# First attention of a two-layer kernel: scores in 32-row array tiles, and O^T without VectorE

**Profile.** One profiled execution on the slowest core, in us unless ns is written; L12 is line 12 of the kernel. 1 busy time (PEld: TensorE's weight loads), 2 busy tenths in 40 slices (PEclk: granted clock), 3 DMA queues, 4 the chain that ended last, 5 costly groups with the idle time before them and its releaser, 6 DMA issues. The chain is left out here.

```text
span 782.3 us, 24404 instructions
## 1 busy us (share of the span) xinstructions
PE 653.4 (84%) x8474; PEld 545.4 (70%) x8474; DVE 608.0 (78%) x1908; ACT 521.8 (67%) x1170; POOL 484.5 (62%) x629
## 2 busy tenths in 40 slices
PE   0578977978878658899877879999999999999975
PEld 0457766766767445799856777888788788878853
DVE  6389999999999862486646778887888788878883
ACT  0679968868869226445433677778777877787763
POOL 3434446657657564354467887787778777876550
PEclk9999989889989859999997999999999999999985
DMA  6580001101110011455410001001100110010000
GB/s 168 163 295 29 22 21 35 42 28 42 35 31 19 22 39 33 116 144 156 130 34 15 16 22 30 23 23 29 30 23 22 30 29 23 22 30 21 7 9 18
DMA packets 52239, 39.67 MB, mean 51 GB/s; under 512 B 7192, under 2 KB 48792, under 8 KB 51736
## 3 DMA queue, kind: packets, MB, share of 16 engines
q1 hardware_dynamic: 35216, 24.07, 10.5%
q0 software_dynamic: 4096, 8.40, 3.5%
q10 hardware_dynamic: 12808, 5.65, 2.6%
HBM read 25.38 MB, written 12.71 MB: 49 GB/s over the span
## 5 line engine op out<-in xcount | busy, mean ns | idle before, releaser
L528 POOL TENSOR_TENSOR p_pr<-p_pr,p_rc 128x512 f32<-128x512 f32 x64 | 67.8, 1060 | 74.5 <-DVE p_rc L649 73.2
L481 ACT ACTIVATE p_qm<-ps_q,p_bqm,cst 128x128 f32<-128x128 f32 x256 | 92.9, 468 | 0.8
L1185 PEld LDWEIGHTS p_w<-l_wo,p_oT 128*128 128x128 f32 x512 | 67.7, 213 | 31.7 <-issue 22.6
L535 POOL DMA_INDIRECT slots_in<-p_x,idx_all x64 | 63.9, 998 | 31.8 <-DVE idx_all L635 16.9
L1185 PE MATMUL p_w<-l_wo,p_oT 128*128 128x128 f32 x512 | 73.0, 302 | 11.1 <-DVE p_y L1424 5.6
L1283 POOL DMA_INDIRECT p_gy<-slots_out,idx_all x64 | 67.5, 1055 | 19.9 <-issue 15.2
L341 PE MATMUL ps_s<-p_kb,p_qm 128*128 128x128 f32 x512 | 72.5, 303 | 0.0
L341 PEld LDWEIGHTS ps_s<-p_kb,p_qm 128*128 128x128 f32 x512 | 70.0, 219 | 0.0
L1334 DVE TENSOR_REDUCE p_mx<-p_s 128x8 f32<-128x512 f32 x64 | 43.8, 684 | 28.4 <-PE p_s L1125 28.4
L862 POOL COPY p_gus<-gu 128x256 f32 x80 | 34.0, 427 | 49.4 <-PE p_psg L878 39.8
L1142 PE MATMUL p_r<-p_xT,l_wq 128*128 128x128 f32 x512 | 63.0, 276 | 1.2 <-ACT p_xT L1240 0.7
(11 more groups left out here) (213 smaller groups left out, 1902.9 us busy)
## 6 DMA issues: line engine op xcount, KB each, us to landing
p_xe<-slots_in SPq DMA_DIRECT2D x80, 64.0 KB, 2.1
slots_out<-p_ye ACTq DMA_DIRECT2D x80, 64.0 KB, 2.0
p_cT<-in_ctx_twice SPq DMA_DIRECT2D x32, 128.0 KB, 2.0
x_all<-in_x SPq DMA_DIRECT2D x8, 256.0 KB, 6.1
out_x<-p_y SPq DMA_DIRECT2D x32, 64.0 KB, 1.6
p_cT<-in_ctx_turned SPq DMA_DIRECT2D x27, 64.0 KB, 1.9
slots_in<-p_zeros SPq DMA_DIRECT2D x1, 1024.0 KB, 5.1
gu<-in_L_ffn_gate_w SPq DMA_DIRECT2D x1, 1024.0 KB, 6.4
```

What stands on the lines that cost most here:

```text
L481: last = act.activation(qm[p][:, :, j, :], ps_q[:, 0, :].rearrange("p (b s) -> p b s", b=2), ACT.Identity, bias=bqm[:, j:j + 1], scale=mas ...
L528: g.tensor_tensor(probs, probs, rc[p][:, 8 * b:8 * b + 8].unsqueeze(2).broadcast_to([P, 8, S]), ALU.mult).then_inc(pr_done, 1)
L535: g.indirect_dma_start(xbuf, bass.IndirectOffsetOnAxis(ap=idx_all[:, t, k:k + 1], axis=0), x2[:, t, :], None, bounds_check=ZERO - 1, oob_i ...
L1185: last = pe.matmul(ps_w[:, 0:D], oT[p][:, c, :, :], wo[:, c, :], start=(c == 0), stop=(c == HP - 1))
```

**Old kernel.**

- time, median of 3: 783.84 us (783.4 to 784.05)
- profiled execution: 784.27 us, span 782.3 us
- whole span, busy: TensorE 84%, VectorE 78%, ScalarE 67%, GpSimd 62%
- 160 to 200 us (first attention), busy of 40 us: TensorE 30.54, VectorE 38.64, ScalarE 31.13, GpSimd 24.98
- the same, granted TensorE clock: 0.90 of full speed

**Computes.**

```python
x = x + L0_xattn(layernorm(x), ctx, ctx)   # 16 heads of 8; the change acts here
x = x + L0_ffn(layernorm(x))               # mixture of 16 experts, top 2, capacity
x = x + L1_xattn(layernorm(x), ctx, ctx)   # 16 heads of 64
x = x + L1_ffn(layernorm(x))               # quantized, 128 -> 512 -> 128

def L0_xattn(query, key, value):           # x: 64 batches of 64 tokens of 128, float32
    q, k, v = (heads(t @ W + b) for t, W, b in ...)       # [B, 16, 64, 8]
    attn = softmax(q @ k.T / sqrt(8))      # (all keys are inside the local window)
    return (attn @ v).merge_heads() @ Wo + bo
```

**Patch.** K is kept whole in `kT`, and Q in four masked copies instead of eight. A score product takes 32 rows and 64 columns of the array; 32 of them per tile, in two phases (`jp` = 0, 1), with the output product of tile t-2 and the transpose of `xln` for tile t+2 between the phases. V is laid out so that P V lands in O^T in natural order, and ScalarE copies it. The addition to x moves from turn t+1 to turn t+2, the later steps (X2, LOG, RANK, SCAT) move back by one turn, and `xln` is made three turns ahead instead of four. VectorE's turn now runs: maximum 0, statistics, subtract 0, the addition to x, maximum 1, `bn_stats`, subtract 1, then sums, inverses, `x2`, `vb` and `xln` as before. Setup (weights, masks, cleared buffers) follows.

```diff
-        X2, LOG, RANK, SCAT = -5, -6, -7, -10
-        BACK, AHEAD = 10, 4
+        X2, LOG, RANK, SCAT = -6, -7, -8, -11
+        BACK, AHEAD = 11, 3
+        ORDER = (0, 1)
...
@@ TensorE, turn
-                    for b in range(2):
-                        ge(pe, sub_done, 2 * t - 1 + b)
-                        for j in range(4):
-                            last = pe.matmul(ps_s[:, b, j, :, :], qm[p][:, b, 2 * j:2 * j + 2, :], kb[p][:, b, :, :], start=True, stop=True)
-                        last.then_inc(s_mm, 1)
+                    ge(pe, sub_done, 2 * t)
+                    for n in range(4):
+                        b, j, jp = n // 2, n % 2, 0
+                        for r, x in ((0, 0), (1, 1), (0, 1), (1, 0)):
+                            rows = slice(32 * (2 * r + jp), 32 * (2 * r + jp) + 32)
+                            ins = pe.matmul(ps_s[64 * x:64 * x + 64, r, b, jp, j, :], qm[p][rows, b, 2 * j + x, :], kT[p][rows, b, :], start=True, stop=True)
+                            if n == 3:
+                                ins.then_inc(s_half, 1)
+                if ts.has(-2):
+                    t, p = ts.at(-2)
+                    pe.wait_ge(oT_done, t + 1)
+                    ge(pe, x1_done, t)
+                    pe.matmul(ps_o[:, 256:256 + D], oT[p % 2][:, :], wo[:, :], start=True, stop=True).then_inc(ao_mm, 1)
+                if ts.has(2):
+                    t, p = ts.at(2)
+                    pe.wait_ge(xln_done, t + 1)
+                    ge(pe, x2T_done, t - 2 + LOG)
+                    pe.transpose(ps_x[:, 0, :], xln[p % 2][:, :], ident).then_inc(turned_x, 1)
+                if ts.has(0):
+                    t, p = ts.at(0)
+                    p %= 2
+                    pe.wait_ge(s_half, 4 * t + 4)
+                    for n in range(4):
+                        b, j, jp = n // 2, n % 2, 1
...
+                            if n == 3:
+                                ins.then_inc(s_mm, 1)
...
                     for b in range(2):
-                        pe.wait_ge(pT_done, 2 * t + 1 + b)
-                        for j in range(4):
-                            last = pe.matmul(ps_o[32 * j:32 * j + 32, b, :], vb[p][:, b, j, :, :], pT[p][:, b, j, :], start=True, stop=True)
-                    last.then_inc(o_mm, 1)
+                        for x in range(2):
+                            for q in range(4):
+                                ins = pe.matmul(ps_o[32 * q:32 * q + 32, S * b:S * b + S], vb[p][:, b, q, 40 * x:40 * x + 32],
+                                                pT[p][:, q // 2, 2 * b + q % 2, S * x:S * x + S], start=(x == 0), stop=(x == 1))
+                                if b == 1 and x == 1:
+                                    ins.then_inc(o_mm, 1)
...
-                if ts.has(-1):
-                    t, p = ts.at(-1)
-                    pe.wait_ge(oT_done, t + 1)
-                    pe.matmul(ps_o[:, 2, :], oT[p % 2][:, :, :], wo[:, :], start=True, stop=True).then_inc(ao_mm, 1)
-                if ts.has(3):
-                    t, p = ts.at(3)
-                    pe.wait_ge(xln_done, t + 1)
-                    ge(pe, x2T_done, t - 3 + LOG + 1)
-                    pe.transpose(ps_x[:, 0, :], xln[p % 2][:, :], ident).then_inc(turned_x, 1)
@@ ScalarE, turn (the copy of xln's transpose moves from the end to the start)
+                if ts.has(-1):
+                    t, p = ts.at(-1)
+                    act.wait_ge(o_mm, 4 * t + 4)
+                    ge(act, ao_mm, t - 1)
+                    act.activation(oT[p % 2][:, :], ps_o[:, 0:P], ACT.Copy).then_inc(oT_done, 1)
...
-                    for r in range(2):
-                        rows = slice(64 * r, 64 * r + 64)
-                        last = act.activation(kb[p][rows, :, r, :], ps_q[rows, 1, :].rearrange("p (b s) -> p b s", b=2), ACT.Identity, bias=bk[rows, :])
-                    last.then_inc(k_done, 1)
-                    for j in range(8):
+                    act.activation(kT[p][:, :, :].rearrange("p b s -> p (b s)"), ps_q[:, 1, :], ACT.Identity, bias=bk[:, :]).then_inc(k_done, 1)
+                    for j in range(4):
@@ VectorE, turn: start
+                    v.wait_ge(s_mm, 4 * t + 4)
                     ge(v, turned_p, 2 * t - 2)
-                    for r in range(2):
-                        v.wait_ge(s_mm, 2 * t + 1 + r)
...
-                    v.tensor_scalar(od[:, :, :], ps_o[:, 0:2, S:2 * S], odd, None, ALU.mult).then_inc(od_done, 1)
...
-                    v.scalar_tensor_tensor(oT[p % 2][:, :, :], ps_o[:, 0:2, 0:S], even, od[:, :, :], ALU.mult, ALU.add).then_inc(oT_done, 1)
@@ VectorE, turn: end
-                if ts.has(4):
-                    t, p = ts.at(4)
-                    v.wait_ge(rs_done, ts.lap(4) + 1)
+                if ts.has(3):
+                    t, p = ts.at(3)
+                    v.wait_ge(rs_done, ts.lap(3) + 1)
                     ge(v, turned_x, t - 1)
                     v.tensor_scalar(xln[p % 2][:, :], mid(x_all, t), mid(mv_all, t)[:, 0:1], mid1(rstd_all, t), ALU.subtract, ALU.mult).then_inc(xln_done, 1)
                 rank(ts, 7)
...
                 rank(ts, 8)
```

More of the change, by code:

```diff
@@ L40 @@
 C_MASK = 384
-C_EVEN, C_ODD = 392, 393
 C_IOTA = 394
@@ L206, in phase1 @@
         bq, bk = sb("p1_bq", [P, 1]), sb("p1_bk", [P, 1])
-        bqm = sb("p1_bqm", [P, 8])
-        bv, bo = sb("p1_bv", [P, D]), sb("p1_bo", [P, D])
+        bqm = sb("p1_bqm", [P, 4])
+        bv, bo = sb("p1_bv", [P, 2, D]), sb("p1_bo", [P, D])
         tri, ones = sb("p1_tri", [P, P], BF16), sb("p1_ones", [P, P], BF16)
@@ L215, in phase1 @@
         xT = [sb(f"p1_xT{i}", [D, P]) for i in range(2)]
-        kb = [sb(f"p1_kb{i}", [P, 2, 2, S]) for i in range(2)]
-        qm = [sb(f"p1_qm{i}", [P, 2, 8, S]) for i in range(2)]
-        pr = [sb(f"p1_pr{i}", [P, 2, 4, 2, S]) for i in range(2)]
+        kT = [sb(f"p1_kT{i}", [P, 2, S]) for i in range(2)]
+        qm = [sb(f"p1_qm{i}", [P, 2, 4, S]) for i in range(2)]
+        pr = [sb(f"p1_pr{i}", [P, 2, 2, 2, 2, S]) for i in range(2)]
         mx, sm, rc = ([sb(f"p1_{n}{i}", [P, 16]) for i in range(2)] for n in ("mx", "sm", "rc"))
         pT = [sb(f"p1_pT{i}", [P, 2, 4, P]) for i in range(2)]
-        vb = [sb(f"p1_vb{i}", [P, 2, 4, 2, 2 * D0]) for i in range(2)]
-        od = sb("p1_od", [P, 2, S])
-        oT = [sb(f"p1_oT{i}", [P, 2, S]) for i in range(2)]
+        vb = [sb(f"p1_vb{i}", [P, 2, 4, 96]) for i in range(2)]
+        oT = [sb(f"p1_oT{i}", [P, P]) for i in range(2)]
         x2 = sb("p1_x2", [P, NT, D])
@@ L271, in phase1 @@
         pre_ld, pre_mm, pre_done = sem("pre_ld"), sem("pre_mm"), sem("pre_done")
-        pre_ps = [ps_s[:, h, :, :, :].rearrange("p j h k -> p (j h k)") for h in range(2)] + [ps_p[:, h, :, :].rearrange("p j n -> p (j n)") for h in range(2)]
+        pre_ps = [ps_s[:, h, :, :, :, :].rearrange("p b i j k -> p (b i j k)") for h in range(2)] + [ps_p[:, h, :, :].rearrange("p j n -> p (j n)") for h in range(2)]
         PRE_SHARE = {}
@@ L306, in _ @@
         def _(pe):
-            pe.wait_ge(w_in, 192)
+            pe.wait_ge(w_in, 160)
             pe.wait_ge(cst_in, 16)
@@ L319, in pre_units @@
                     if part < 2:
-                        pe.wait_ge(sub_done, 2 * NT)
+                        pe.wait_ge(exp_done, 2 * NT)
                     else:
@@ L345, in turn @@
                     p %= 2
-                    for b in range(2):
-                        pe.wait_ge(pr_done, 2 * t + 1 + b)
-                        ge(pe, pT_done, 2 * t - 1 + b)
+                    for i, r in enumerate(ORDER):
+                        pe.wait_ge(pr_done, 2 * t + 1 + i)
+                        ge(pe, pT_done, 2 * t - 1 + i)
                         for j in range(4):
-                            last = pe.transpose(ps_p[:, b, j, :], pr[p][:, b, j, :, :], ident)
+                            last = pe.transpose(ps_p[:, r, j, :], pr[p][:, r, j // 2, j % 2, :, :], ident)
                         last.then_inc(turned_p, 1)
@@ L354, in turn @@
                     pe.wait_ge(x2_done, t + 1)
-                    pe.wait_ge(xT_done, (t + 3 - LOG) if not isinstance(t, int) else min(t + 3 - LOG, NT))
+                    pe.wait_ge(xT_done, min(t + 3 - LOG, NT))
                     pe.transpose(ps_x[:, 1, :], x2[:, t, :], ident).then_inc(turned_x2, 1)
@@ L369, in turn @@
                     pe.wait_ge(x2T_done, t + 1)
-                    pe.wait_ge(vb_done, (t + 1 - LOG) if not isinstance(t, int) else min(t + 1 - LOG, NT))
+                    pe.wait_ge(vb_done, min(t + 1 - LOG, NT))
                     if ts.full(LOG - 1):
@@ L426, in _ @@
         def _(act):
[L427 to L432, removed]
+            for dst, src in ((wq[:, :], w["wq"]), (wk[:, :], w["wk"]), (wv[:, :], w["wv"]), (wr[:, :], w["wr"]), (wo[:, :], w["wo"]), (bq[:, :], cols(w["bq"])),
+                             (bk[:, :], cols(w["bk"])), (bv[:, 0, :], spread(w["bv"])), (bv[:, 1, :], spread(w["bv"])), (bo[:, :], spread(w["bo"]))):
```

(153 more changed lines are left out.)

20 lines of the change are left out of this document (8 added, 12 removed).

**Predicted.** VectorE was taken to bound the first attention at 7.41 us per tile; net +0.2 to +0.3 us over 32 tiles, 6 to 10 us, plus 1 to 2 us at the end, less a little at the start, gave 790 us, range 776 to 801.

**After the run.** The kernel now needs 6.2% more time.

The changed kernel takes 832.69 us (median of 4, 828.79 to 837.39), against 783.94 us for the kernel before: ratio 1.062, 95% interval 1.056 to 1.068. It is 48.8 us slower. The profiled execution took 837.39 us, span 835.6 us; its last first maximum of the first attention starts at 308.85 us, where the kernel before had it at 262.48, so 46 us of the difference arise there.

A forecast was written before the change was run, and what follows sets the result against it.

The forecast's parts named there:

- The wait: First attention, turn start: VectorE's first maximum waits for the transpose of `xln` and the second score phase, about 1.0 us per turn.
- Its size at the full clock: VectorE's stand-still per turn: transpose 0.27 us, partly overlapped, scores 0.6, hand-overs and drain 0.2, about 1.0 us.
- The gain: First attention, per tile: 0.52 us from two instructions leaving VectorE, and some 0.2 us from ScalarE's shorter queue.
- the two instructions on O^T: VectorE, odd and even half of O^T, 342 and 348 ns: removing them is worth 2 x 0.26 = 0.52 us per tile.
- ScalarE's shorter queue: First attention: returns some 0.2 of the 0.27 us per tile in which VectorE idled.
- the prediction's own sum: First attention, per tile: 7.41 - 0.52 + 1.0 = 7.89 us, some 0.2 returned; net +0.2 to +0.3 us.
- The strongest way to the other side: Second phase and transpose far below 1 us, or covered by VectorE's tail: 0.6 us per tile back, 765 us; faster 0.22.

**Why the prediction was right in direction and far too small.**

The forecast was 790 us (776 to 801), slower; measured were 832.7 us against 783.9, 48.8 us slower. **The main cause is the order that the change gave TensorE and VectorE, about 30 us; a lower TensorE clock adds about 17 us.** With the transpose of `xln` put behind the second score phase, and nothing else changed, the kernel took 802.8 us (30 us back). With unread wide products on TensorE in addition, it took 786.4 us (another 16 us), 0.2% over the kernel before. The two add up whichever comes first: with wide filler alone and the order kept it took 815.5 us, 17 us back.

- **The wait was read rightly.** The prediction said that VectorE's last regular work of a turn, `xln`, would be transposed between the two score phases of the next, so that VectorE's first maximum must wait for the transpose and the second phase. In the trace after VectorE waits for the second phase ahead of its first maximum: 1.15 us at the full clock in a turn without router work (a plain turn), 49.2 us in all, where the kernel before had 1.0. With that order alone put into the kernel before, with its old products, the kernel took 819.9 us, 35 us more.
- **Its size at the full clock was nearly right.** 1.0 us was forecast (0.27 transpose, partly overlapped, 0.6 scores, 0.2 the rest); 1.15 was measured: 0.06 from the end of `xln` to the transpose, 0.26 to the phase, and 0.84 from its start to the maximum (0.69 of it the phase).
- **The gain was mis-sized.** 0.52 us per turn was to come back from the two instructions on O^T that leave VectorE, and 0.2 more from ScalarE's shorter queue, which set against 1.0 left +0.2 to +0.3 us per tile. With the order undone and the full clock, a plain turn took 6.07 us against 6.20: 0.13 us. The two LayerNorm outputs at the turn's end, `x2` and `xln`, got longer instead, 0.49 and 0.47 us against 0.30 and 0.34; counted to the start of the next instruction, 0.41 and 0.50 against 0.21 and 0.25, which is 0.45 us of the gain. So the net at the full clock was 7.19 - 6.20 = +0.99 us, 32 us over 32 turns, where 6 to 10 were forecast. With 0.13 us in the place of 0.72, the prediction's own sum would have given about 0.9 us per turn, 28 us in all and a time above its range.
- **The clock was missing from the sum.** The prediction took TensorE's durations at the clock of the kernel before (0.92 over 60 to 260 us). After, it was about 0.66. At 1.2 GHz a score phase takes 1.13 instead of 0.69 us, and a plain turn 9.25 instead of 7.19, for TensorE is then late by itself: in one such turn `xln` is done at 176.42 us, and TensorE turns to it only at 176.99. With the order undone the clock was still only 0.83 in the profiled execution, and 18 us stayed in the median.
- **The clock falls at a stand-still of TensorE in both kernels; with the small products it comes back late.** In the kernel before, TensorE stands still for about 3 us in a turn with router work; the clock falls there and is back 3 to 7 us later. In the changed kernel it falls about as often and stays low for up to 75 us: from 156.8 to 231.7 us TensorE was busy for 66.66 of 74.90 us at 0.50. TensorE's share of busy time does not explain this. In the kernel before with the new order alone it was busy for 141 of 200 us and the clock was 0.94. With the order undone and ten unread small products (32 rows, 64 columns) in each of two gaps, it was busy for 47.15 of 47.50 us and the clock stayed at 0.50 all the while; that kernel took 825 us at best. With three wide ones (128 rows and columns) in each gap, the clock was 0.957 over the whole execution and the time 786.4 us. That small products in the place of wide ones keep the clock low once it has fallen fits these runs. It is argued from them and not shown by itself: whether it is the scores or P V was not tried, nor what about the products counts, nor a kernel without the stand-stills. (Six small products in each gap, 796.4 us, decided nothing: they filled the gaps less than the wide ones did.)

The Trainium skill, page "TensorE: Matmul & The Clock Gate", Part 1, says that the clock is one of two rates, and is set by how busy the array has been. On the two rates this trace agrees (0.69 and 1.13 us for the same phase); on the second, busy time as the profile records it did not order the clocks of these runs (0.50 with TensorE busy for 47.15 of 47.50 us), and the measurement decides.

The strongest way to the other side (the transpose and the second phase covered, 765 us) did not happen. It would not have in this form: with the wait gone, the kernel is at 802.8 us with the clock as it falls, and at 786.4 with the clock held up.

**What to carry to other kernels.**

When work moves to another place in an engine's program, ask which engine's last work of a turn it waits for, and who waits for what stands behind it: one transpose between two score phases cost 30 us here, and moving it a few lines down gave it back. When wide products are cut into many small ones, TensorE's durations may not be taken over at the old clock: read the granted clock by stretch, look where it falls and how long it stays low, hold it against the duration of one and the same instruction (here 0.69 or 1.13 us for a score phase), and test it with unread products in the gaps, wide ones and small ones of the same length. An instruction that leaves a busy engine is worth what the turn gets shorter (0.13 us here), not its duration (0.69) and not the distance to the next start (0.52).

**What the runs showed of the hardware that was not expected.**

- TensorE, busy for 47.15 of 47.50 us with mostly small products, stayed at a granted clock of 0.50 all that time; busy for 141 of 200 us with wide products, it had 0.94.
- More work on TensorE made the kernel faster: four unread 128-row products per turn took the changed kernel from 832.7 to 815.5 us.
- `x2` and `xln` on VectorE, which read and write SBUF alone, end just after GpSimd's multiplications when they run beside them: 109.81 and 110.80 us in the timeline after, against 109.72 (the first of its two, estimated as 108.68 + 1.04) and 110.72 (the second). Being beside them is not enough: in the kernel before, `x2` started at 89.76 us, 0.10 us ahead of the end of such a multiplication, and took 0.30 us. That they wait for the one that is running is a reading of the traces and was not tested.
